# A four-part transformer kernel: the layer norm moved into the attention stage, one half of the experts' outputs read back earlier, and the scan stage's constants loaded one stage earlier

**Profile.** How to read it: one execution, slowest core, us unless ns; L and a number is a source line. 1 busy time by engine, 2 the same in 40 slices (tenths; PEclk the granted TensorE clock), 3 DMA queues, 4 the chain that set the end, 5 groups by cost and what they waited for, 6 DMA issues and landing times. The chain is left out here.

```text
span 2532.9 us, 31998 instructions
## 1 busy us (share of the span) xinstructions
PE 2267.2 (90%) x10784; PEld 1750.5 (69%) x10784; DVE 1773.7 (70%) x3415; ACT 1291.8 (51%) x2254; POOL 1352.0 (53%) x1099
## 2 busy tenths in 40 slices
PE   3699999999999999999685699899899886999993
PEld 2588888888888888888552466566566554777772
DVE  6467676767767676767586698898898896633334
ACT  2255555555555554555466575776766653123331
POOL 0244444444444444444285698997997993243330
PEclk7799999999999999999887799999999998899997
DMA  7555555555554555443436756566465532369846
GB/s 286 210 187 184 186 194 185 190 196 184 181 198 178 193 181 198 176 179 141 166 122 210 239 186 201 185 185 196 160 209 185 187 108 87 117 245 341 339 140 224
DMA packets 148848, 485.09 MB, mean 192 GB/s; under 512 B 24720, under 2 KB 62096, under 8 KB 124880
## 3 DMA queue, kind: packets, MB, share of 16 engines
q1 hardware_dynamic: 141168, 458.30, 51.8%
q0 software_dynamic: 7520, 24.74, 2.8%
HBM read 365.52 MB, written 117.47 MB: 191 GB/s over the span
## 5 line engine op out<-in xcount | busy, mean ns | idle before, releaser
L674 POOL TENSOR_SCALAR att_probs<-att_probs,att_recip 128x512 f32<-128x512 f32 x256 | 179.0, 702 | 370.5 <-DVE att_recip L751 370.5
L1852 POOL TENSOR_TENSOR mix_drive<-mix_du,mix_rows 128x512 f32<-128x512 f32 x256 | 326.6, 1282 | 49.4 <-DMA mix_rows<-bc_d 14.3
L1924 DVE TENSOR_TENSOR_SCAN mix_state<-mix_state,mix_drive 128x512 f32<-128x512 f32 x256 | 312.9, 1222 | 30.7 <-POOL mix_drive L1852 17.8
L593 ACT ACTIVATE att_probs<-att_s,att_bias,att_rq 128x512 f32<-128x512 f32 x256 | 199.9, 781 | 228.3 <-DVE att_bias L747 228.2
L1704 ACT ACTIVATE mix_state<-mix_delta,mix_a 128x512 f32<-128x512 f32 x256 | 175.8, 690 | 228.7 <-DVE mix_drive L1935 187.0
L1837 POOL TENSOR_TENSOR mix_y<-mix_y,mix_drive 128x512 f32<-128x512 f32 x180 | 230.7, 1282 | 45.5 <-DVE mix_drive L1935 45.2
L1613 PE MATMUL mix_down<-mix_wd,mix_hT 128*128 128x512 f32 x512 | 234.0, 600 | 7.4 <-DVE residual_x L1955 7.4
L599 ACT CAST att_pT<-att_pt 128x512 fp32r<-128x512 f32 x256 | 143.6, 590 | 169.6 <-PE att_pt L450 169.5
L746 DVE TENSOR_REDUCE att_nmax<-att_s 128x1 f32<-128x512 f32 x256 | 174.7, 683 | 63.8 <-PE att_s L101 63.6
L787 DVE TENSOR_TENSOR att_pT<-att_pt,att_pT 128x512 fp32r<-128x512 f32 x256 | 170.0, 685 | 62.3 <-ACT att_pT L599 55.4
L99 PE MATMUL att_w<-att_w_qkv,att_cx 128*128 128x256 f32 x512 | 155.8, 304 | 27.7 <-DVE att_w_qkv L733 27.7
(11 more groups left out here) (378 smaller groups left out, 6659.1 us busy)
## 6 DMA issues: line engine op xcount, KB each, us to landing
att_xn<-normT SPq DMA_DIRECT2D x32, 2048.0 KB
mix_gu<-guT SPq DMA_DIRECT2D x64, 1024.0 KB
split_w<-att_expert_w SPq DMA_DIRECT2D x32, 1536.0 KB, 6.4
lead_w<-split_w SPq DMA_DIRECT2D x16, 3072.0 KB, 11.4
att_cx<-ctxT SPq DMA_DIRECT2D x32, 1024.0 KB
mix_rows<-bc_d SPq DMA_DIRECT2D x128, 256.0 KB, 5.0
guT<-att_ffnT SPq DMA_DIRECT2D x32, 512.0 KB, 6.1
mix_wd<-wdT SPq DMA_DIRECT2D x16, 1024.0 KB
```

Source lines behind the costliest of these rows:

```text
L593: act.activation(probs[:, n, :], ps_s[n % 2][:, :], ACT.Exp, bias=bias[:, n:n + 1], scale=rq[:, n:n + 1], accum_out=sums[:, n:n + 1]).then ...
L674: pool.tensor_scalar(probs[:, n, :], probs[:, n, :], recip[:, n:n + 1], 1.0, ALU.mult, ALU.mult).then_inc(s_pn, 1)
L1852: pool.tensor_tensor(drive[q % RING][:, :], du[i % DUS][:, :], rows[g % ROWS][:, 0, :], ALU.mult).then_inc(s_drive, 1)
L1924: dve.tensor_tensor_scan(h[:, :], h[:, :], drive[q % RING][:, :], 0.0, ALU.mult, ALU.add).then_inc(s_scan, 1)
```

**Timings so far.**

| what | us |
| --- | --- |
| median of three runs | 2540.94 |
| the profiled execution: its own time / its span | 2534.64 / 2532.9 |
| TensorE busy / VectorE busy in the span | 2267.2 / 1773.7 |
| first transpose of `ctx` rows by TensorE, norm stage | 5.74 |
| one batch's Newton iterations on DVE, 11.49 to 14.28 | 2.8 |
| first score matmul of attention | 101.80 |
| scan stage: first scan on DVE | 1411.23 |
| last scatter of expert outputs, issued / landed | 2493.97 / 2496.7 |
| last add to `x` ends | 2522.5 |

**Reference program.**

```python
x = x + cross_attention(layernorm(x), ctx, Wq, Wk, Wv, Wo, gq, gk)      # q and k rms-normed for each head
x = x + hadamard_ffn(layernorm(x), SU_ug, SU_dp, Wscale_ug, Wscale_dp, W_up, W_gate, W_down)   # inner 2048
x = x + selective_scan(ctx, gate=layernorm(x), in_proj_w, conv_w, x_proj_w, dt_proj_w, A_log, D)
x = x + moe(layernorm(x), Wr, bias, Wg, Wu, Wd, sWg, sWu, sWd)          # top 2 of 16, and a shared expert
```

```python
topk_val, topk_idx = jax.lax.top_k(softmax(xt @ Wr.T + bias), 2)
routed = topk_val[:, 0] * expert(topk_idx[:, 0], xt) + topk_val[:, 1] * expert(topk_idx[:, 1], xt)
```

**Change tried.** The norm's stage is gone. Attention loads the rows of `x` and `ctx` itself, into buffers that it needs only later, and the norm's work is laid between the first batch's projections; batch 0's parts, and `ctx` of batches 0 and 1, are used where they are made. POOL takes the reciprocal root in one `pow` instruction and splits the first head pair's weights. The scan stage's constants are loaded in the preparation stage. In the expert stage each token's output of its expert with the lower number goes to the first partial array; that array is read back once the tiles of experts 0 to 14 have landed, and ACT issues the final stores.

```diff
--- before.py
+++ after.py
...
-def stage_norm(nc, stage, xs, xT, ident, x, ctx, ctxT):
...
-                    newton_rsqrt(dve, own, rstd[:, :], var_eps[:, :], guess[:, :], work[:, :])
...
-def stage_attention(nc, xs, xT, ctxT, Wq, Wk, Wv, Wo, gq, gk, W_gate, W_up, guT, Wg, Wu, Wd, split_w, ident):
+def stage_attention(nc, xs, x, ctx, xT, ctxT, Wq, Wk, Wv, Wo, gq, gk, W_gate, W_up, guT, Wg, Wu, Wd, split_w, ident):
...
+        ew_rows = ew[:, :, :].bitcast(F32).rearrange("p a n -> p (a n)")
+        crows = [ew_rows[:, b * TB * CD:(b + 1) * TB * CD].rearrange("p (t d) -> p t d", t=TB) for b in range(B - 1)]
+        crows.append(raw_o[:, :, :].rearrange("p h d -> p (h d)").rearrange("p (t d) -> p t d", t=TB))
+        normed = [probs[:, i * TB:(i + 1) * TB, :] for i in range(2)]
+        wo_flat = wo[:, :, :, :, :].rearrange("p a h c d -> p (a h c d)")
+        outT = [xn, pT, wo_flat.rearrange("p (h k s) -> p h k s", h=2, k=KD), pT]
+        coutT = [cxs[0], cxs[1], oT, oT]
...
+                def load_rows(b):
+                    sp.dma_start(crows[b], ctx[b].rearrange("(t p) d -> p t d", p=P)).then_inc(s_crows[b], 16)
+                    rows = x[b * S:(b + 1) * S, :].rearrange("(t p) d -> p t d", p=P)
+                    sp.dma_start(xs[:, b * TB:(b + 1) * TB, :], rows).then_inc(s_x[b], 16)
+
+                def store_ctx(b):
+                    sp.wait_ge(s_clo, 2 * (b + 1))
+                    sp.dma_start(ctxT[b], coutT[b][:, :, :, :].bitcast(F32)).then_inc(s_cst[b], 16)
+
+                def store_norm(b):
+                    sp.wait_ge(s_nlo, TB * (b + 1))
+                    sp.dma_start(xT[b], outT[b][:, :, :, :].bitcast(F32)).then_inc(s_nst[b], 16)
+
                 sp.sem_inc(s_fst, 16)
-                sp.dma_start(ident_sb[:, :], ident).then_inc(s_const, 16)
+                sp.dma_start(ident_sb[:, :], ident).then_inc(s_ident, 16)
+                load_rows(0)
+                load_rows(1)
+                load_weights(0)
                 sp.dma_start(gains[:, 0:1], gq.rearrange("(p a) -> p a", a=1)).then_inc(s_const, 16)
                 sp.dma_start(gains[:, 1:2], gk.rearrange("(p a) -> p a", a=1)).then_inc(s_const, 16)
-                load_weights(0)
-                load_ctx(0)
-                sp.dma_start(xn[:, :, :, :].bitcast(F32), xT[0]).then_inc(s_xn, 16)
-                load_wo(0)
+                load_rows(2)
+                load_rows(3)
                 load_ffn(0, 0)
-                load_ctx(1)
+                store_ctx(0)
+                store_norm(0)
+                store_ctx(1)
+                store_norm(1)
+                store_norm(2)
+                store_ctx(2)
+                sp.wait_ge(s_ctr, 2 * 3)
                 load_expert(0)
                 sp.wait_ge(s_q, 2)
+                sp.wait_ge(s_nst[0], 16)
+                sp.wait_ge(s_nst[1], 16)
                 sp.dma_start(xn[:, :, :, :].bitcast(F32), xT[1]).then_inc(s_xn, 16)
+                store_ctx(3)
+                load_wo(0)
+                store_norm(3)
...
+                        if i < 2:
+                            sp.wait_ge(s_cst[i], 16)
+                            sp.wait_ge(s_cst[i + 2], 16)
                         load_ctx(i + 2)
...
+                def turn_ctx(b):
+                    pe.wait_ge(s_crows[b], 16)
+                    for u in range(2):
+                        if b:
+                            pe.wait_ge(s_clo, 2 * b + u - 1)
+                        for n in range(2 * KC):
+                            t, k = divmod(n, KC)
+                            tr = pe.transpose(ps_s[u][:, n * P:(n + 1) * P], crows[b][:, 2 * u + t, k * P:(k + 1) * P],
+                                              ident_sb[:, :])
+                        tr.then_inc(s_ctr, 1)
+
+                def turn_norm(b):
+                    for t in range(TB):
+                        pe.wait_ge(s_normed, b * TB + t + 1)
+                        if b or t >= 2:
+                            pe.wait_ge(s_nlo, b * TB + t - 1)
+                        for k in range(KD):
+                            tr = pe.transpose(ps_pt[t % 2][:, k, :], normed[b % 2][:, t, k * P:(k + 1) * P], ident_sb[:, :])
+                        tr.then_inc(s_ntr, 1)
+
+                pe.wait_ge(s_ident, 16)
+                turn_ctx(0)
+                turn_norm(0)
+                turn_ctx(1)
+                pe.wait_ge(s_w, 1)
+                pe.wait_ge(s_clo, 2)
                 kv(cxs[0], "k", 0, 0, s_k)
                 kv(cxs[0], "k", 1, 1, s_k)
-                pe.wait_ge(s_xn, 16)
+                turn_norm(1)
+                pe.wait_ge(s_w, 2)
+                pe.wait_ge(s_nlo, TB)
                 queries(0, 2)
                 pe.wait_ge(s_kc, 1)
                 queries(1, 0)
+                turn_norm(2)
+                turn_ctx(2)
                 pe.wait_ge(s_kn, 1)
                 turn_k(0, 1)
                 pe.wait_ge(s_qlo, 1)
                 turn_k(1, 2)
+                pe.wait_ge(s_ones, 1)
                 pe.wait_ge(s_qsq, 2)
                 sums_q()
                 pe.wait_ge(s_qlo, 2)
                 kv(cxs[0], "v", 0, 0, s_v)
+                turn_norm(3)
+                turn_ctx(3)
                 pe.wait_ge(s_ktlo, 1)
                 kv(cxs[0], "v", 1, 1, s_v)
+                pe.wait_ge(s_clo, 2 * B)
                 score(0, 0)
...
+                        if j == 1:
+                            pe.wait_ge(s_clo, 4)
+                        else:
+                            pe.wait_ge(s_cx[j % 2], 16 * (j // 2))
...
+                def ctx_hi(b):
+                    if b == 3:
+                        act.wait_ge(s_cst[2], 16)
+                    for u in range(2):
+                        act.wait_ge(s_ctr, 2 * b + u + 1)
+                        act.copy(coutT[b][:, 0, :, 2 * u * P:2 * (u + 1) * P].rearrange("p k (t n) -> p t k n", t=2),
+                                 ps_s[u][:, :].rearrange("p (t k n) -> p t k n", t=2, k=KC)).then_inc(s_chi, 1)
+
+                def norm_hi(b):
+                    if b == 3:
+                        act.wait_ge(s_nst[1], 16)
+                    for t in range(TB):
+                        act.wait_ge(s_ntr, b * TB + t + 1)
+                        act.copy(outT[b][:, 0, :, t * P:(t + 1) * P], ps_pt[t % 2][:, :, :]).then_inc(s_nhi, 1)
+
                 act.sem_inc(s_exp, 2)
-                act.wait_ge(s_gain, 1)
+                ctx_hi(0)
+                norm_hi(0)
+                ctx_hi(1)
                 copy_k(0, 0)
                 copy_k(0, 1)
+                norm_hi(1)
                 q_parts(0, 0)
                 q_parts(0, 1)
+                norm_hi(2)
+                ctx_hi(2)
+                act.wait_ge(s_gain, 1)
                 kt_hi(0, 0)
                 kt_hi(0, 1)
                 v_hi(0, 0)
+                norm_hi(3)
+                ctx_hi(3)
...
+                        act.wait_ge(s_nst[3], 16)
                     pt_hi(i, b, 0, 0)
...
+                def invert(b):
+                    pool.wait_ge(s_var, b + 1)
+                    pool.tensor_tensor(rstd[:, b, :], var_eps[:, b, :], power[:, 0:TB], ALU.pow).then_inc(s_rstd, 1)
+
+                def first_weights(n, cols):
+                    pool.wait_ge(s_raw, 48)
+                    pool.tensor_scalar(w[:, 0, cols], raw[:, cols], 1.0, 1.0, ALU.mult, ALU.mult).then_inc(s_whi, 1)
+                    pool.wait_ge(s_whi, n + 1)
+                    pool.tensor_tensor(w[:, 1, cols], raw[:, cols], w[:, 0, cols].bitcast(F32),
+                                       ALU.subtract).then_inc(s_w, 1)
+
                 pool.memset(power[:, :], -0.5).then_inc(s_power, 1)
+                pool.wait_ge(s_power, 1)
+                invert(0)
+                invert(1)
+                first_weights(0, slice(NQ, NQ + 2 * NKV))
+                first_weights(1, slice(0, NQ))
                 square_k(0)
-                pool.wait_ge(s_power, 1)
+                invert(2)
                 norm_k(0)
+                invert(3)
...
+                def normalize(b):
+                    dve.wait_ge(s_rstd, b + 1)
+                    if b >= 2:
+                        dve.wait_ge(s_ntr, TB * (b - 1))
+                    for t in range(TB):
+                        dve.tensor_scalar(normed[b % 2][:, t, :], xs[:, b * TB + t, :], meanvar[:, b, t, 0:1],
+                                          rstd[:, b, t:t + 1], ALU.subtract, ALU.mult).then_inc(s_normed, 1)
+
+                def norm_lo(b):
+                    for t in range(TB):
+                        dve.wait_ge(s_nhi, b * TB + t + 1)
+                        part = slice(t * P, (t + 1) * P)
+                        dve.tensor_tensor(outT[b][:, 1, :, part], ps_pt[t % 2][:, :, :], outT[b][:, 0, :, part].bitcast(F32),
+                                          ALU.subtract).then_inc(s_nlo, 1)
...
+                norm_stats(0)
+                ctx_lo(0)
+                normalize(0)
+                norm_stats(1)
```

(135 more changed lines are left out.)

54 lines of the change are left out of this document (27 added, 27 removed).

**After the run.** The edit saved 2.3% of the run time.

The changed kernel took 2480.41 us (median of 4 runs, 2476.91 to 2482.69) against 2540.73 for the kernel before: 60.3 us less, a ratio of 0.9769 with a 95% interval of 0.9753 to 0.9786. The profiled execution took 2479.53 us, with a span of 2477.7 beside 2532.9 before. The profiled pair is thus 55.2 us apart and the medians 60.3: the execution of the kernel before that was profiled was a quick one of its kind.

The account below looks back on a forecast made before the run. The prediction took TensorE's idle time in three places on the path to the end as the loss: 32 us at the start, 13 at the scan stage and 10.5 at the end, 55.5 in sum, giving 2485 us, between 2472 and 2503.

Parts of the forecast that it names:

- three idle stretches: TensorE idle at the start, the scan stage's opening and the end: 32, 13 and 10.5 us gained, 55.5 in sum.
- The start: Before attention's first score: merging the norm's stage moves that score from 101.8 to about 68 us, 34 less.
- Newton's iterations: In the norm's work, 2.8 us a batch: replaced by one POOL instruction, worth some 9 us in all.
- The stall that the exchange of buffers brings: Attention's first iteration: batch 3's stores and the buffer exchange may stall it by 2 us, leaving 32 gained.
- The scan stage: At its opening: without the constants' loads, first gate and scan start at about 1396 instead of 1410.5, 14 us gained.
- The step that all engines waited for the last constant: Scan stage's opening, 1386.2 us: one constant's issue holds the queue 9.05 us, everything waits for the last until 1410.5.
- The 1 us of cost in the preparation: Preparation's queue: the constants' 10 us of issue stand there, where stores have slack; 1 us taken off the gain.
- The tail: From 2496.8 us to the end: transfer-bound; 4 MB read earlier leave 8 MB, 10 to 11 us gained.
- The way to the other side: Long stages: without pauses TensorE's clock might drop, 2.5% costing 57 us, ending at 2542; chance of slower 0.03.

Follow-up runs that it names:

- the second profile: The changed kernel run once more with nothing altered, beside the run with Newton's iterations on DVE: 2477.46 us, ratio 0.9755 against the kernel before.

**Why the prediction was right, and which terms were mis-sized.**

The forecast was 2485 us (2472 to 2503), 55.5 us less, from three idle stretches, 32, 13 and 10.5 us; measured were 2480.4 us and 60.3 us less. The main cause of the gain is that nearly the same work no longer stands behind three serial waits (for the norm's stores and the first weights, for the scan stage's constants, for the last read-back of the experts' outputs), and more than half of it comes from the first: with the norm moved into the attention stage alone the kernel took 2504.7 us against 2540.9, 36.2 us less. The constants alone gave 17.7 us and the early read-back alone 13.9. These three add up to 67.8, against 60.3 for all together; by the ratios it is 70.1 against 58.7. Each has an interval of some 10 to 17 us in width, so a plain sum is just allowed and not shown. Counted by the stretches of the profiles it is 40.4 less 2.4 at the start, 14.1 less 2.3 at the scan stage and 10.5 in the tail, together 60.3. That this meets the difference of the medians to the tenth is luck: the profiled pair itself is 55.2 us apart, and the first score alone comes at 100.7 to 103.4 us in four profiles of equal start. By the same count the forecast's misses partly cancel: 6.0 us too little at the start, 1.2 too much at the scan stage.

**The start, forecast 34 us less 2, measured 40.4 less 2.4.** The forecast counted 13 us for the last store and the barrier, 12 for loading and splitting the first weights, and 9 for Newton's iterations (the reciprocal root of the norm's variances, computed on DVE before and by POOL after). Two terms of this sum were mis-sized. Newton's iterations are worth 11.1 us, not 9: put back on DVE inside the merged stage they moved the first score from 62.6 to 73.8 us and the kernel from 2477.5 to 2488.8. All four rounds of 2.8 us count in full, because DVE bounds the merged start: it is busy for 45.0 of the 53.2 us from 8.2 to 61.4. And the sum held nothing for the 20.3 us that the first projections took by themselves, 81.5 to 101.8, in which DVE was busy for only 6.5 us. In the merged stage TensorE does them while DVE works on the norm of later batches. Newton's share explains 2.1 of the 6.4 us that the forecast missed; the other 4.3 are put down to this overlap by the timeline, no run isolates them. The idle DVE of that stretch was to be seen in its busy times. A rival stands beside the overlap, and no run excludes it: TensorE's granted clock in that stretch was 0.77, and 0.87 from 22.1 to 61.4 us in the changed kernel, where it does the same projections. What speaks for the overlap is that TensorE is busy for only 30.8 of the 53.2 us that DVE bounds.

**The stall that the exchange of buffers brings, forecast 2 us, measured 2.4.** ACT waits 4.5 us in the changed kernel's first iteration until batch 3's normed rows have been stored from the buffer that the turned probabilities need, and 2.4 us reach the path by the third iteration: from the first score to POOL's third split of expert weights it is 110.1 us in the mean of four kernels with the merged start, and 107.7 in the mean of four without. That the whole 2.4 come from this wait wasn't tried.

**The scan stage, forecast 14 us less 1 in the preparation, measured 14.1 less 2.3.** The step that all engines waited for the last constant was right: with the constants loaded in the preparation and nothing else changed, the first scan came 10.4 us after the opening instead of 25.0. Of the two things that the change does there, the wait held the first tile: in the kernel before its data had landed when POOL used them at 1397.1, 10.9 us after the opening, and TensorE, ACT and DVE still stood until 1410.5 for a constant issued only at 1404.9, behind the slow ones. Whether separate semaphores alone would have done the same wasn't tried. The mis-sized term is the first gate matmul. The forecast had the data 8 to 10 us after the opening, at 1396, and 14 gained; the gate, which waits for its own weights, came 12.1 us after it instead of 24.3, 12.1 gained. The rest of the stage takes equally long when counted from the gate (710.2 and 709.8 us, means of four profiles each), and the 2.3 us are what it seems to lose when counted from the first scan. That the forecast's 14 meets the first scan's 14.1 is thus luck. The 1 us of cost in the preparation can't be seen: the means of four profiles each are 139.7 us with the loads and 139.2 without, in a spread of 3.4.

**The tail, forecast 10 to 11 us, measured 10.5.** It was sized as 12 MB at the rate of the kernel before, less the 4 MB that move under the last expert's tiles. With the early read-back alone the tail took 25.6 us instead of 36.1; that the kernel then gained 13.9 us by the medians, 3.4 more than its tail, stays unexplained. That transfer bounds it, and not SP's issue, is shown by the kernel in which ACT issued the final stores and nothing else was changed: 2538.4 us, a ratio of 0.9994 (0.9978 to 1.0009), though its first store went out 6.5 us after the first load instead of 14.2. The Trainium skill, "DMA: Bandwidth & Descriptors", section "Issuing engines are not separate DMA queues", says that concurrent issue from several engines "will only save the time on the sequencer it takes to initiate the DMA". The trace agrees: the tail took 36.9 us at 341 GB/s, beside 36.1 us at 349 GB/s in the kernel before.

**The way to the other side, a lower clock without the pauses, did not come.** The mean granted clock of the whole span rose from 0.944 to 0.954 of 2.4 GHz, and the pauses explain it: they are recorded at about 0.50 (the 1.2 GHz level), and 55.2 us at 0.50 taken out of 2532.9 at 0.944 leave 0.954. In attention from its first score it was 0.98 to 0.99 in every kernel. The profiled pair does show that stretch 8.4 us longer, and it would be easy to blame the merged start for all of it. But it goes with the granted clock. At 0.99 it took 1143.3, 1146.3 and 1146.3 us with the old start and 1147.0 with the merged one; at 0.98 it took 1152.0 with the old start and 1151.8, 1153.5 and 1153.5 with the merged one. So at an equal clock little is left, which agrees with the 2.4 us above, and most of the 8.4 is the clock. That three of four profiles with the merged start drew the lower value, against one of four without, may be chance; eight profiles don't decide it.

**What to carry to other kernels.**

Between two stages count not only the time in which nothing runs, but also every stretch in which one engine works alone: its work may hide behind the engine that bounds the merged stretch (here the likely source of 4.3 us). Whatever is then taken from the bounding engine counts in full (11.1 us for 11.2 us of Newton's iterations). Look for the engine that starts last behind a wait, here TensorE's gate, and size the gain by it. Tiny strided loads belong in a stage whose queue has slack, and engines should not share one semaphore for constants and data that are needed at different times. A tail that reads and writes at full rate gets shorter by bytes, not by another issuer: move the reads whose data are final early.

**What the runs showed of the hardware.**

**DVE instructions wait for POOL's to end.** The four normalisations of a batch (128x512, one input) took 1.92 us together with POOL idle, and 5.65 us while POOL split the first weights and then squared `k`; 5.70 in the second profile, and 5.39 in that with Newton's iterations on DVE, where the split ran beside the first batch instead. Two of the four hold the difference, at 23.1 and 26.2 us of the changed kernel's timeline:

```profile
23.11 2.71 DVE L834 TENSOR_SCALAR att_probs<-residual_x,att_meanvar,att_rstd 128x512 f32<-128x512 f32 x1
23.15 2.39 POOL L707 TENSOR_TENSOR att_w_qkv<-att_raw_qkv,att_w_qkv 128x1024 fp32r<-128x1024 f32 x1
...
25.93 2.10 POOL L667 TENSOR_TENSOR att_ksq<-att_kn 128x1024 f32<-128x1024 f32 x1 [0.39 <-ACT att_kn L545]
26.20 2.11 DVE L834 TENSOR_SCALAR att_probs<-residual_x,att_meanvar,att_rstd 128x512 f32<-128x512 f32 x1
```

Each ends 0.28 us behind the POOL instruction beside it (25.82 and 25.54, 28.31 and 28.03). With Newton's iterations on DVE three normalisations do so, at 0.27 to 0.29 us. DVE's subtractions of the low parts, which take one input from PSUM, kept their 0.69 us beside the same split (19.9 to 23.2 us). The Trainium skill, "GPSIMD Engine Reference", section "Key points", says that GpSimd shares its SBUF interfaces with VectorE, with contention for DVE instructions in a 2-port perf mode or with two SBUF inputs. The trace agrees that only some DVE instructions are hit; which mode the normalisations ran in stands in no row. It is 3.7 us on the engine that bounds the start. So moving the weights' split from DVE to POOL, 3.8 us of DVE work before (two times 0.69 and 1.23), gave, by these rows, nearly all of its worth back. A kernel without that move wasn't tried.

**The same transfers issue at different speeds.** The 8 KB of `SU_dp` in 4-byte pieces held SP's queue for 9.05 us at the scan stage's opening (8.7 to 9.5 in four profiles), and for 5.29 us in the preparation (4.9 to 5.3 in four). What makes the difference wasn't tried.

**Equal code spreads by stretches.** Attention's 6434 matmuls took 1143.3 to 1152.0 us in kernels whose attention stage is the same, and the expert loop 252.5 to 258.2, of which waits for the experts' weights in TensorE's queue make a part (6.5 us in all in the profile of the kernel before, 2.2 in that with 252.5). A comparison of one pair of profiles can be off by 8 us in one stretch, nearly as much as the smallest of the three gains here (10.5).
